# First attention of a fused transformer kernel: the values of two key steps and the sums of a pair in one TensorE group

**Profiler page.** One profiled execution on the slowest core, in us unless ns is written; L12 is line 12 of the kernel. 1 busy time (PEld: TensorE's weight loads), 2 busy tenths in 40 slices (PEclk: granted clock), 3 DMA queues, 4 the chain that ended last, 5 costly groups with the idle time before them and its releaser, 6 DMA issues. The chain is left out here.

```text
span 2603.2 us, 36054 instructions
## 1 busy us (share of the span) xinstructions
PE 2480.4 (95%) x12212; PEld 1703.6 (65%) x12212; DVE 1730.8 (66%) x3817; ACT 1107.6 (43%) x2817; POOL 1028.5 (40%) x825
## 2 busy tenths in 40 slices
PE   7899999999799999998989999889999799999999
PEld 3344444444488888887767777667777556667887
DVE  6577676765355555556649999859999723335887
ACT  2246555555333333332327777627777521111111
POOL 1349787886311111110027676525444310002442
PEclk9979999999899999999999999999999999999999
DMA  6632222213300000000312110010000098873101
GB/s 205 217 57 42 47 51 42 42 21 111 125 17 16 16 16 16 16 1 10 109 57 80 35 30 13 17 49 17 17 18 1 16 352 294 299 266 95 49 25 65
DMA packets 170392, 193.65 MB, mean 74 GB/s; under 512 B 85630, under 2 KB 115326, under 8 KB 169840
## 3 DMA queue, kind: packets, MB, share of 16 engines
q1 hardware_dynamic: 158704, 178.90, 21.9%
q0 software_dynamic: 11520, 12.64, 1.5%
HBM read 161.95 MB, written 54.53 MB: 83 GB/s over the span
## 5 line engine op out<-in xcount | busy, mean ns | idle before, releaser
L704 ACT ACTIVATE probs<-bank 128x512 f32<-128x512 f32 x512 | 277.8, 595 | 244.7 <-PE bank L567 243.1
L654 DVE TENSOR_REDUCE neg<-bank 128x1 fp32r<-128x1024 f32 x256 | 301.1, 1215 | 121.4 <-PE bank L557 121.4
L495 POOL TENSOR_TENSOR probs<-probs 128x1024 f32<-128x1024 f32 x128 | 302.9, 2390 | 136.9 <-PE bank L576 136.4
L1662 POOL TENSOR_SCALAR mix<-mix,sm 128x256 f32<-128x256 f32 (+1 forms) x256 | 232.0, 917 | 180.0 <-DVE sm L1554 179.6
L1603 ACT ACTIVATE ms<-ms,sm 128x256 f32<-128x256 f32 (+1 forms) x512 | 247.6, 486 | 123.8 <-DVE sm L1525 122.8
L884 POOL TENSOR_TENSOR up_lo<-up_raw,up_hi 128x1024 fp32r<-128x1024 f32 x16 | 46.2, 2908 | 389.9 <-ACT up_hi L872 389.9
L1525 DVE CUSTOM_DVE_ANT_0 ms<-bank,misc 128x256 f32<-128x256 f32 (+1 forms) x512 | 184.9, 399 | 5.4 <-PE bank L1441 3.0
L567 PE MATMUL bank<-q_parts,k_parts 97*128 97x512 f32 x512 | 187.4, 445 | 0.7 <-ACT probs L704 0.7
L567 PEld LDWEIGHTS bank<-q_parts,k_parts 97*128 97x128 f32 x512 | 86.9, 189 | 146.3 <-ACT probs L704 82.8
L557 PE MATMUL bank<-k_parts,q_parts 96*128 96x512 f32 x512 | 153.8, 421 | 7.4 <-DVE neg L654 5.5
L1909 POOL TENSOR_TENSOR up_lo<-up_raw,up_hi 128x1024 fp32r<-128x1024 f32 x11 | 26.2, 2386 | 330.2 <-ACT up_hi L1878 330.2
(11 more groups left out here) (227 smaller groups left out, 5845.3 us busy)
## 6 DMA issues: line engine op xcount, KB each, us to landing
ewg<-in_L_ffn_Wg_dram SPq DMA_DIRECT2D x32, 704.0 KB, 6.7
ewu<-in_L_ffn_Wu_dram SPq DMA_DIRECT2D x32, 704.0 KB, 8.0
ewd<-in_L_ffn_Wd_dram SPq DMA_DIRECT2D x32, 512.0 KB, 5.3
q_parts<-qk_dram SPq DMA_DIRECT2D x48, 256.0 KB, 4.2
w_dram<-w_parts SPq DMA_DIRECT2D x16, 512.0 KB, 3.5
up_raw<-in_L_ffn_W_dram SPq DMA_DIRECT2D x16, 512.0 KB, 4.0
ewd<-in_L_ffn_Wd_dram SPq DMA_DIRECT2D x32, 192.0 KB, 5.9
qk_dram<-qk_hi SPq DMA_DIRECT2D x20, 256.0 KB, 2.2
```

Of the source, the lines that this page charges most:

```text
L495: pool.tensor_tensor(probs[:, even, half, :], probs[:, even, half, :], probs[:, odd, half, :], ALU.add).then_inc(S["paired"], 1)
L654: dve.tensor_reduce(neg[:, U % HPT, q:q + 1], bank[:, 2 * (n % 2):2 * (n % 2) + 2, :], AX.XY, ALU.max, negate=True).then_inc(S["max"], 1)
L704: act.activation(probs[:, s % BUFS, j, :], bank[:, 4 + j % 2, :], ACT.Exp, scale=scale).then_inc(S["exps"], 1)
L1662: pool.tensor_scalar(mix[:, p % 2, h, 0:w], mix[:, p % 2, h, 0:w], sm[:, p % 3, 8 + h:9 + h], None, ALU.mult).then_inc(S["probs"], 1)
```

**Starting point.**

| what | before |
|---|---|
| median of three runs | 2603.95 us (2601.21 to 2610.17) |
| the profiled execution | 2604.97 us, its span 2603.2 us |
| steps of the first attention in the span | about 152 us to 670 us |
| TensorE busy, 300 to 400 us | 97.25 of 100.00 us |
| ScalarE / VectorE / GpSimd busy, 300 to 400 us | 52.54 / 66.54 / 76.21 us |
| granted TensorE clock, 300 to 400 us | 1.00 |
| one exponential (128x512) on ScalarE, mean over the kernel | 595 ns |
| one sum of a pair's halves (128x1024) on GpSimd, mean | 2390 ns |

**Reference program.**

```python
scores = jnp.einsum('bhqd,bhkd->bhqk', Qr, Kr) / HEAD_DIM ** 0.5
weights = jax.nn.softmax(scores, axis=-1)
out = jnp.einsum('bhqk,bhkd->bhqd', weights, V_rep)
out = out.transpose(0, 2, 1, 3).reshape(b, s, d)
return out @ W_o
```

**Modification.** Two steps and their pair are one iteration of TensorE. The two groups of value matmuls, one with the sums in front of it, become one group: values of both steps of the pair before, then sums of the pair before that. Ahead of it stand the first two scores of the pair; behind it the other six and the first two of the next pair alternate with the four peaks. The parts of a projection are laid between the scores of a pair, one projection in each of the four pairs of a turn, where two pairs took two projections each. The pair's sum is written over the odd step's buffer, once the values of both steps are done. The reciprocals stand behind four maxima, two in each of two pairs, and the GpSimd normalization stands ahead of the last pair of a turn.

```diff
@@ -409,7 +409,8 @@
     SLOTS0, STEPS0, EXPS0 = HEADS * SUBS, TURNS * QB, HPT * QB
     PERIOD, PARTS0, LATER = 7, D // CW, 5
     RING = 4
-    FLAT = (TURNS * QB * 2 - LEAD * SUBS) // 2
+    MATES = TURNS * QB // 2
+    FLAT = -(-(SLOTS0 - LEAD * SUBS) // 4)
     with ExitStack() as ctx:
         qp, kp = t["qp"], t["kp"]
         wo = sb(ctx, "wo0", [P, KD, D])
@@ -491,8 +492,8 @@
                     for x in range(2):
                         half = slice(2 * x, 2 * x + 2)
                         wait(pool, S["exps"], HPT * (V * QB + s) + 2 * x + 2)
-                        wait(pool, S["valued"], V * QB + s)
-                        pool.tensor_tensor(probs[:, even, half, :], probs[:, even, half, :], probs[:, odd, half, :],
+                        wait(pool, S["valued"], V * QB + s + 1)
+                        pool.tensor_tensor(probs[:, odd, half, :], probs[:, even, half, :], probs[:, odd, half, :],
                                            ALU.add).then_inc(S["paired"], 1)
 
                 def norm(V):
@@ -530,14 +531,14 @@
 
                 for V in range(TURNS):
                     for s in range(1, QB, 2):
+                        if V and s == QB - 1:
+                            norm(V - 1)
                         pair(V, s)
                         slot = (V * QB + s) // 2
                         j, m = slot // PERIOD, slot % PERIOD
                         if j < PARTS0:
                             for n in range(16 * m // PERIOD, 16 * (m + 1) // PERIOD):
                                 mix(16 * j + n)
-                        if V and s == QB - 1:
-                            norm(V - 1)
                 norm(TURNS - 1)
 
             @block.tensor
@@ -578,16 +579,25 @@
                                        skip_group_check=True)
                     mm.then_inc(S["valued"], 1)
 
-                def sums(N):
-                    V, s = 2 * N // QB, 2 * N % QB
-                    wait(pe, S["paired"], 2 * N + 2)
-                    if s == 0:
+                def sums(M):
+                    V, s = 2 * M // QB, 2 * M % QB + 1
+                    wait(pe, S["paired"], 2 * M + 2)
+                    if s == 1:
                         wait(pe, S["d_taken"], V)
                     for j in range(HPT):
                         mm = pe.matmul(bank[HD0 * j:HD0 * (j + 1), 7, :], ones[:, 0:HD0],
-                                       probs[:, s % BUFS, j, :], start=(s == 0), stop=(s == QB - 2),
+                                       probs[:, s % BUFS, j, :], start=(s == 1), stop=(s == QB - 1),
                                        skip_group_check=True)
                     mm.then_inc(S["weighed"], 1)
+
+                def project_part(cc, q, k):
+
+                    if k == 0:
+                        wait(pe, S["max"], SUBS * LEAD + 4 * ((cc + 1) * QT0 + 1) * QB // 2 + 4 * q + 1)
+                    mm = pe.matmul(bank[:, 0, :], oT[:, (KD * cc + k) % (KD + 1), q * P:(q + 1) * P], wo[:, k, :],
+                                   start=(k == 0), stop=(k == KD - 1))
+                    if k == KD - 1:
+                        mm.then_inc(S["y"], 1)
 
                 def project(cc, q, to):
 
@@ -610,34 +620,49 @@
                 wait(pe, S["const"], 2)
                 for n in range(LEAD * SUBS):
                     peaks(n)
-                for V in range(TURNS):
+                for j in range(2):
+                    score(0, 0, j)
+                for M in range(MATES):
+                    V, s = divmod(2 * M, QB)
                     cc = V // QT0
-                    for s in range(QB):
-                        N = V * QB + s
-                        n = 2 * N + LEAD * SUBS
-                        projects = cc and V % QT0 == 1 and 2 <= s < 2 + SUBS
-                        if not projects:
-                            peaks(n)
-                        score(V, s, 0)
-                        score(V, s, 1)
+                    n = 4 * M + LEAD * SUBS
+                    projects = cc and V % QT0 == 1
+                    flattens = range(4 * (M - FLAT), 4 * (M - FLAT) + 4) if 0 <= M - FLAT < HT0 // 4 else range(0)
+                    if M:
+                        values((2 * M - 2) // QB, (2 * M - 2) % QB)
+                        values((2 * M - 1) // QB, (2 * M - 1) % QB)
+                    if M > 1:
+                        sums(M - 2)
+                    score(V, s, 2)
+                    peaks(n)
+                    score(V, s, 3)
+                    for k in flattens[:2]:
+                        flatten(k)
+                    score(V, s + 1, 0)
+                    peaks(n + 1)
+                    if projects and s == 0:
+                        wait(pe, env["p0"]["wo"], 16)
+                        wait(pe, S["normed"], KD * cc)
+                    for k in range(KD):
                         if projects:
-                            wait(pe, S["max"], min(n, SLOTS0) - 1)
-                            project(cc - 1, s - 2, 0)
-                        if s % 2 and N > 1:
-                            sums(N // 2 - 1)
-                        if N:
-                            values((N - 1) // QB, (N - 1) % QB)
-                        score(V, s, 2)
-                        score(V, s, 3)
-                        if projects:
-                            wait(pe, S["added"], (cc - 1) * SUBS + s - 1)
-                            peaks(n)
-                        peaks(n + 1)
-                        if 0 <= N - FLAT < HT0 // 2:
-                            flatten(2 * (N - FLAT))
-                            flatten(2 * (N - FLAT) + 1)
+                            project_part(cc - 1, s // 2, k)
+                        if k:
+                            score(V, s + 1, k)
+                        if k == 2 and not projects:
+                            peaks(n + 2)
+                    for k in flattens[2:]:
+                        flatten(k)
+                    if projects:
+                        wait(pe, S["added"], (cc - 1) * SUBS + s // 2 + 1)
+                        peaks(n + 2)
+                    peaks(n + 3)
+                    if M + 1 < MATES:
+                        score((2 * M + 2) // QB, (2 * M + 2) % QB, 0)
+                        score((2 * M + 2) // QB, (2 * M + 2) % QB, 1)
+                values(TURNS - 1, QB - 2)
                 values(TURNS - 1, QB - 1)
-                sums(TURNS * QB // 2 - 1)
+                sums(MATES - 2)
+                sums(MATES - 1)
                 wait(pe, F["flat"], HT0)
                 for q in range(SUBS):
                     project(NC - 1, q, q)
@@ -674,20 +699,19 @@
 
                 for n in range(LEAD * SUBS):
                     maximum(n)
-                for V in range(TURNS):
+                for M in range(MATES):
+                    V, s = divmod(2 * M, QB)
                     cc = V // QT0
-                    for s in range(QB):
-                        n = 2 * (V * QB + s) + LEAD * SUBS
-                        if cc and V % QT0 == 1 and 2 <= s < 2 + SUBS:
-                            add(cc - 1, s - 2, 0)
-                        maximum(n)
-                        if V and 3 <= s < 3 + SUBS:
-                            invert(V - 1, s - 3)
-                        maximum(n + 1)
-                        N = V * QB + s - FLAT
-                        if 0 <= N < HT0 // 2:
-                            flattened(2 * N)
-                            flattened(2 * N + 1)
+                    n = 4 * M + LEAD * SUBS
+                    for m in range(4):
+                        if m == 2 and cc and V % QT0 == 1:
+                            add(cc - 1, s // 2, 0)
+                        maximum(n + m)
+                        if 0 <= M - FLAT < HT0 // 4:
+                            flattened(4 * (M - FLAT) + m)
+                    if V and s in (2, 4):
+                        invert(V - 1, s - 2)
+                        invert(V - 1, s - 1)
                 for part in range(SUBS):
                     invert(TURNS - 1, part)
                 for q in range(SUBS):
@@ -697,10 +721,11 @@
             def _(act):
                 def exponent(V, s, j):
                     wait(act, S["scored"], HPT * (V * QB + s) + j + 1)
-                    if j == 0:
-                        wait(act, S["weighed"], (V * QB + s) // 2 - 1)
-                        if s % 2:
-                            wait(act, S["valued"], V * QB + s - BUFS + 1)
+                    M = (V * QB + s) // 2
+                    if s % 2 == 0 and j % 2 == 0:
+                        wait(act, S["paired"], 2 * (M - 2) + 1 + j // 2)
+                    if s % 2 and j == 0:
+                        wait(act, S["weighed"], M - 1)
                     act.activation(probs[:, s % BUFS, j, :], bank[:, 4 + j % 2, :], ACT.Exp,
                                    scale=scale).then_inc(S["exps"], 1)
 
```

**After the run.** Slower: a run takes 0.74% more time than it did.

The changed kernel takes 2623.58 us (median; 2622.08 to 2627.24), the kernel before in the same session 2603.45 us. The ratio is 1.0074, with a 95% interval of 1.006 to 1.0087: slower by 0.74%. The profiled execution has a span of 2622.6 us, 19.4 us more than before.

A forecast was written before the change was run, and what follows sets the result against it. The prediction took TensorE's order of work to set the attention, with ScalarE's trip only just hidden. Plain pairs +14, denominators +3, flattening +2 and the end +2 us gave +21, hedged to +16: 2620 us, range 2588 to 2640 us.

The forecast's parts named there:

- The trip through ScalarE: Plain pairs: score, exponential and free bank only just hidden before; behind the merged group, TensorE waits before three or four scores.
- Saved entry and exit: Value groups on TensorE: one entry into and one exit from a group fewer per pair, saving 0.3 to 0.4 us.
- Waits: TensorE's scores waiting for banks in a plain pair: 0.8 us a pair in place of 0.1 us.
- Plain pairs: 48 plain pairs: each about 7.35 us in place of 7.06 us, +14 us in all.
- The strongest way to the other side: Banks come free sooner, alternation hides every wait, 0.35 us saved over 64 pairs: 2582 us; chance of faster 0.27.
- Pairs with projections: Pairs that hold a projection: come out even.
- Taking the denominators: Once a turn, taking them now delays the first exponential behind a group: +3 us in all.
- The end: End of the block: GpSimd's sum of 4.65 us now waits for the last values, +2 us.
- Flattening: The few pairs with flattening lose 2 us.
- took 5 us off its sum: Hedge on the whole kernel for waits that may be overstated: from +21 us to +16 us.

**Why the prediction was right, and where its parts missed.**

I forecast 2620 us, with a chance of 0.55 for slower; 2623.58 us was measured against 2603.45 us. The working of a plain pair came out in its parts; one of its limits was left out, and of the terms around it several missed and cancelled.

- **Main cause: one long group on TensorE in place of two leaves ScalarE and VectorE waiting, and their work then has to fit into what is left.** An undisturbed plain pair is 7.42 us in place of 7.06 us. Of the eight exponentials of a pair, six must follow each other in the stretch between two groups, where before only two had to in each of two stretches and the others ran under the groups. That stretch takes 4.71 us, in place of 4.21 us for the two together. With the merged group taken apart again (and scores and peaks two by two with it), the rest of the change kept, a mean plain pair went back from 7.44 to 7.08 us and the kernel from 2623.58 to 2612.72 us. With the group kept and only the scores set two by two, a pair took 7.86 us and the kernel 2646.93 us, so the group and not the order of scores and peaks costs the time.
- **The trip through ScalarE was named rightly as a limit, but it is only one of two.** The prediction held that a score's bank comes back too late and that this makes three or four waits per pair; in the trace five of the eight loads for scores wait for an exponential, and the last score loads 0.05 us after the sixth exponential ends. What it left out is VectorE: the fourth peaks of a pair need the second maximum, and from the first score to the next group this way alone takes 4.61 us, where the way over the exponentials takes 4.71 us. With exponentials of half the width a pair fell only from 7.44 to 7.33 us, with maxima of half the width not at all, with both to 6.80 us.
- **Saved entry and exit, forecast 0.3 to 0.4 us a pair: about 0.34 us.** The groups were 1.85 + 1.00 us and are 2.71 us, which is 0.14 us; and with half-width exponentials in the kernel before, where no score waits, the two scores behind a group and the two ahead of the next take 0.57 and 0.56 us where their matmuls make up 0.46 us, so 0.10 us more on each side. The sum is an estimate. The Trainium skill ("TensorEngine Tiling (Array Packing)", Key Properties) says that changing the tiling mode drains the TensorE; score matmuls use all 128 columns of the array, value matmuls 32, so each group has such a change on both sides. The traces agree that these sides cost something; that the drain is the whole of the 0.34 us no run here shows.
- **Waits, forecast to grow from 0.1 to 0.8 us a pair: from about 0.08 to 0.79 us**, by the same estimate. The two terms give -0.34 + 0.71 = +0.37 us, and +0.36 us was measured, where the prediction had +0.3 us. But the 0.79 us are not ScalarE's alone, as the halved runs show.
- **Plain pairs, forecast +14 us: +13.3 us over 44 pairs, in part by luck.** 0.36 us in each would be 15.8 us. Three pairs of before had waited 0.62 to 0.72 us for GpSimd's sum, and these waits are gone, since the sums are multiplied a pair later. The prediction did not have this gain.
- **The strongest way to the other side**, that banks come free soon enough, so that 0.35 us stay saved in 64 pairs and the kernel takes 2582 us, did not come about. The saving was there, but the waits were more than twice as large; even with both exponentials and maxima shortened the kernel took 2587.42 us.
- **Pairs with projections, forecast even: +3.1 us in three turns.** One projection in each pair makes the next peaks wait until VectorE has added the result to X, 0.55 us in each of 12 pairs. Before, values and scores stood between, and no peaks waited for it. With the merged group taken apart these turns cost even 9.8 us more than in the kernel before, so there the merged order was 6.7 us better.
- **Taking the denominators, forecast +3 us: about nothing.** A pair in which ScalarE copies them takes 7.50 us in place of 7.42 us, once a turn, but the kernel before had such a pair in each turn too, 7.15 us in place of 7.06 us, where ScalarE copies the outputs.
- **The end, forecast +2 us: +4.2 us.** GpSimd's last sum, 4.64 us, must wait until both last value steps are done, and begins 2.1 us after the last group starts, where it had begun 1.43 us ahead of that. Of the 4.2 us, 0.9 us is only that the last group begins with one more step of values. About 2.7 us is the later sum of GpSimd, which was forecast; the last 0.7 us was not: the final sums on TensorE take 1.94 us in place of 1.18 us, at a granted clock of 0.50 in place of 0.85, after TensorE had been idle for 4.01 us in place of 2.22 us. Against the 4.2 us stands a start that is 2.5 us earlier, not forecast, 0.9 us of it again the different beginning of a group, and a last pair that is 0.6 us shorter.
- **Flattening, forecast +2 us: +2.6 us** in four pairs.
- The prediction took 5 us off its sum of 21 us, for waits that might be overstated. The sum as it stood was the better number: the spans differ by 19.4 us. That it comes so near is luck in part: the denominators (3 us too many), the vanished waits for GpSimd and the earlier start stand against what the projections, the end and the plain pairs cost beyond the forecast.

Not tried alone: the later sum of GpSimd and the place of the reciprocals. With the merged group taken apart the plain pairs, with both in their new place, took 7.08 us, so neither costs time there; in the merged order this was not shown.

**What to carry to other kernels.**

Before grouping matmuls to save changes of shape, count what the other engines do during the group: work that had been spread over two stretches must fit in one, and each engine has its own chain (score, exponential, free bank; peaks, maximum, free bank). Lay out both chains over a whole period; here they took 4.71 and 4.61 us, and then halving one shows next to nothing, and only halving both shows what they hide. A saved entry and exit was worth about 0.34 us here, so merging a group may not cost more than that in waits; it cost 0.71 us. When measuring such a saving, count the matmuls on both sides of the group as well: inside the group only 0.14 us of it shows.

**What was not expected of the hardware.**

- TensorE's busy time does not show the waits. In the stretch of 345 to 420 us it is busy for 73.65 us before and 74.80 us after, although the pairs are longer after. Columns of the next rows: stretch, its length, then PE, PEld, DVE, ACT and POOL busy, granted clock, share of the DMA engines, GB/s; first the kernel before:

```profile
345.00:420.00 75.00, 73.65 (x422) 35.61 (x415) 57.02 (x53) 47.02 (x88) 68.72 (x48) 1.00 0.25 47
```

and the changed one:

```profile
345.00:420.00 75.00, 74.80 (x404) 34.07 (x402) 54.72 (x50) 48.14 (x87) 64.87 (x44) 1.00 0.25 47
```

The counts (422 and 404 records of matmuls, in plain pairs alone) tell what the busy time hides: less work in the same stretch, at a clock of 1.00 in both.
- The trip from a score to its bank's next use: 363.38 to 364.57, 1.19 us from the load for the first score behind the group to the load for the score that takes its bank, of which the exponential is 0.6 us.
